# Filler products on the tensor engine, an emptier VectorE at both ends, and other groups of input statistics in an eight-layer attention kernel

### What is the reference?

```python
xn = layernorm(x)                       # x: 8 sequences x 512 x 128, float32
h = xn
for layer in range(8):                  # linear attention with elu + 1 feature maps, 16 heads of 8
    q, k, v = phi(h @ wq + bq), phi(h @ wk + bk), h @ wv + bv
    kv = einsum('bshd,bshm->bhdm', k, v)
    z = 1 / (einsum('bshd,bhd->bsh', q, k.sum(axis=1)) + 1e-6)
    h = ln(h + einsum('bshd,bhdm,bsh->bshm', q, kv, z) @ wo + bo, g1, be1)
    h = ln(h + gelu(h @ w1 + c1) @ w2 + c2, g2, be2)
s = ln(h, gf, bef)
e = expert with the largest probability for the mean of ln(xn) (8 experts, hidden size 64)
g = silu(gate * (relu(xn_ln @ W_down[e] + b_down[e]) @ W_up[e] + b_up[e]))
out = x + s * g
```

### What does the change do?

1. TensorE gets `pe_keep_busy`, products of two constants into a bank that nothing reads at that time: 8 ahead of the first fold, 5 behind the first state's transposes, 7 behind the columns' transpose, 11 inside period (0, 0) and 5 inside period (0, 1), there behind a new wait for `h1_s`.
2. The columns of gains and offsets go from VectorE to ScalarE (`act_cols`), the first layer's two affines to GpSimd (`pool_first_affines`).
3. The input's statistics go in groups (0), (1), (2, 3), (4), (5), (6, 7) in place of (0), (1), (2, 3, 4), (5), (6, 7), and their norms are issued at other places.
4. At the end sequence 4's gate goes from GpSimd to VectorE, which now has 4, 5, 6 and 7; for 4 and 5 the silu's result stays in its PSUM bank. Two small shift computations go from VectorE to GpSimd, the last reciprocal deviation is taken in two calls, and the stores' order is changed.

```diff
-        FIN_POOL, GATE_POOL = 6, 5
+        FIN_POOL, GATE_POOL = 6, 4
...
+        def pe_keep_busy(pe, products):
+            for _ in range(products):
+                nc.tensor.matmul(att_ps[:, 0, :], ident[:, :], centre[:, :], start=True, stop=True)
...
             pe.wait_ge(s["const_ready"], CONSTS_EARLY)
+            pe_keep_busy(pe, 8)
             pe.wait_ge(s["raw_a0"], 3 * 16)
...
-        STATS_GROUPS = [(0, 1), (1, 2), (2, 5), (5, 6), (6, 8)]
+        STATS_GROUPS = [(0, 1), (1, 2), (2, 4), (4, 5), (5, 6), (6, 8)]
...
-        def dve_cols(dve):
+        def act_cols(act):
...
+        def pool_first_affines(pool):
...
-            nc.scalar.activation(gate_tm[:, w, :, :], e_up_bank[i], ACT.Silu,
+            out = gate_tm[:, w, :, :] if w < GATE_POOL or w in tail_ps else e_up_bank[i]
+            nc.scalar.activation(out, e_up_bank[i], ACT.Silu,
                                  scale=gate_bc[:, w:w + 1]).then_inc(s["gated"], 1)
...
-        def dve_tail_shift(dve, first, last, calls):
+        def pool_tail_shift(pool, first, last, calls):
             c = slice(first * TT, last * TT + TT)
-            nc.vector.tensor_tensor(tl_m[:, c], tl_mv[:, c, 0], tl_r[:, c], ALU.mult).then_inc(s["tl_mr_s"], 1)
...
         def dve_gate_tail(dve, w):
-            bank = tail_ps[w]
...
+            if w in tail_ps:
+                bank, factor = tail_ps[w], gate_tm[:, w]
+                dve.wait_ge(s["fin_tail"], TT * (w - 5))
+            else:
+                bank, factor = e_up_bank[w], z_tm[:, w]
+                dve.wait_ge(s["fin_ready"], w + 1)
+            nc.vector.tensor_tensor(bank, factor, bank, ALU.mult).then_inc(s["gate_tail"], 1)
+            dve.wait_ge(s["gate_tail"], w - GATE_POOL + 1)
+            nc.vector.tensor_tensor(gate_tm[:, w], bank, x_tm[:, w], ALU.add).then_inc(y_ready[w], 1)
...
-                for w in (0, 1, 2, 3, 5, 6, 4, 7):
+                for w in (0, 1, 2, 4, 5, 3, 6, 7):
...
                 pe_fold_att_first(pe)
                 pe_state_transpose(pe, 0, 0)
+                pe_keep_busy(pe, 5)
                 pe.wait_ge(s["qk_ready"], 2)
                 pe_period(pe, -1, SEQS - 1)
                 pe_cols(pe)
-                pe_period(pe, 0, 0)
-                pe_period(pe, 0, 1, lambda: pe_fold_w1_first(pe))
+                pe_keep_busy(pe, 7)
+                pe_period(pe, 0, 0, lambda: pe_keep_busy(pe, 3), 4, 0, 4)
+
+                def first_fold():
+                    pe_fold_w1_first(pe)
+                    pe.wait_ge(s["h1_s"], 1)
+                pe_period(pe, 0, 1, first_fold, 2, 3, 0)
...
                 act_period(act, -1, SEQS - 1, None, lambda: act_rstd_x(act, 2))
+                act_cols(act)
                 act_xz(act, 2)
+                act_rstd_x(act, 3)
+                act_period(act, 0, 0)
                 act_xz(act, 3)
-                act_period(act, 0, 0)
...
-                act_tail_rstd(act, 3, S_F6, S_F7)
+                act_tail_rstd(act, 4, S_F7, S_F7)
...
-                def first_affines():
-                    dve_cols(dve)
-                    dve_affines(dve, 0)
-                dve_period(dve, 0, 0, None, None, first_affines)
-                dve_stats(dve, 3)
-                dve_period(dve, 0, 1)
+                dve_period(dve, 0, 0, None, None, lambda: dve_stats(dve, 3))
                 dve_shift_x(dve, 3)
                 dve_stats(dve, 4)
+                dve_period(dve, 0, 1)
...
-                final_gate(nc.vector, dve, 5)
-                final_residual(nc.vector, dve, 5)
-                dve_gate_tail(dve, 6)
-                dve_gate_tail(dve, 7)
+                for w in range(GATE_POOL, SEQS):
+                    dve_gate_tail(dve, w)
```

More of the change, by code:

```diff
@@ L154, in build @@
             z1n t1_ps z1hi_s z1lo_s up gelu down z2n
-            fin_in fin_rows y_a y_s zf_n last_c y_d fin_c fin_tail gate_tail fin_mul fin_ready out_sent
+            fin_in fin_rows y_a y_s zf_n last_c y_d fin_c fin_tail gate_tail fin_mul fin_ready fin_gated out_sent
             tl_st_s tl_mv_s tl_ln_s tl_r_s tl_mr_s tl_sh_s ew_scaled""".split()
@@ L158, in build @@
         y_ready, expert_in = ([sem(f"{n}{w}") for w in range(SEQS)] for n in ("y_ready", "expert_in"))
-        FIN_POOL, GATE_POOL = 6, 5
-        fin_gated = [sem("fin_gated_pool"), sem("fin_gated_dve")]
+        FIN_POOL, GATE_POOL = 6, 4
         LOADS_A, LOADS_B = 8 * 16, 8 * 16
@@ L480, in pe_ffn_cols @@
             nc.tensor.transpose(t_ps[:, 0:6], ffn_rows[0:6, :], ident[0:6, 0:6]).then_inc(s["ffn_cols_ps"], 1)
-        def dve_cols(dve):
-            dve.wait_ge(s["cols_ps"], 1)
+        def act_cols(act):
+            act.wait_ge(s["cols_ps"], 1)
             for i, (v, first, scale) in enumerate(((V_G1, 0, 1.0), (V_BE1, 0, 1.0 / D), (V_G2P, 1, 1.0), (V_BE2P, 1, 1.0 / D))):
[L485 to L490, removed]
+                nc.scalar.activation(layer_vecs[:, first:first + L, v:v + 1],
+                                     down_flat[:, i * L:(i + 1) * L].rearrange("p (v l) -> p l v", l=L), ACT.Identity,
+                                     scale=scale).then_inc(s["lv_ready"], 1)
+        def pool_first_affines(pool):
+            nc.gpsimd.memset(layer_vecs[:, 0, V_G2P:V_G2P + 1], 1.0).then_inc(s["lv_ready"], 1)
+            nc.gpsimd.memset(layer_vecs[:, 0, V_BE2P:V_BE2P + 1], 0.0).then_inc(s["lv_ready"], 1)
+            pool.wait_ge(s["lv_ready"], 6)
+            pool.sem_inc(s["pool_waited"], 1)
+            nc.gpsimd.tensor_copy(lv[:, :], layer_vecs[:, 0, :]).then_inc(s["aff_s"], 1)
+            pool.wait_ge(s["aff_s"], 1)
+            for out, g, be in ((aff_att, V_G2P, V_BE2P), (aff_ffn, V_G1, V_BE1)):
+                nc.gpsimd.tensor_scalar(out[:, :], centre[:, :], lv[:, g:g + 1], lv[:, be:be + 1],
+                                        ALU.mult, ALU.add).then_inc(s["aff_s"], 1)
         def dve_ffn_cols(dve):
@@ L810, in pe_bank_job, with pe_period @@
             return None
-        def pe_period(pe, l, b, between=None):
+        def pe_period(pe, l, b, between=None, behind_kvo=0, behind_queries=0, behind_state=0):
             p, att, ln1, ffn, ln2, proj, state = stages(l, b)
@@ L843, in pe_period @@
                 pe_kvo(pe, p)
+            if behind_kvo:
+                pe_keep_busy(pe, behind_kvo)
             if ffn:
@@ L853, in pe_period @@
                 pe_qn_transpose(pe, p)
+            if behind_queries:
+                pe_keep_busy(pe, behind_queries)
             if ffn:
@@ L859, in pe_period @@
                 pe_state_transpose(pe, p + 2, (b + 2) % SEQS)
+            if behind_state:
+                pe_keep_busy(pe, behind_state)
             if att:
@@ L1202, in build @@
         FIRST_LAST = UNITS - SEQS
-        tail_ps = {6: small_ps, 7: down_ps}
+        tail_ps = {6: small_ps[:, :, :], 7: down_ps[:, :, :]}
         def dve_h2_tail(dve, u):
@@ L1256, in dve_tail_stats @@
                 nc.vector.bn_aggr(tl_mv[:, slot * TT + t, :], tl_st[:, slot * TT + t, :]).then_inc(s["tl_mv_s"], 1)
-        def dve_tail_shift(dve, first, last, calls):
+        def pool_tail_shift(pool, first, last, calls):
             c = slice(first * TT, last * TT + TT)
-            nc.vector.tensor_tensor(tl_m[:, c], tl_mv[:, c, 0], tl_r[:, c], ALU.mult).then_inc(s["tl_mr_s"], 1)
-            dve.wait_ge(s["tl_mr_s"], calls)
-            nc.vector.tensor_tensor(tl_sh[:, c], ones[:, c], tl_m[:, c], ALU.subtract).then_inc(s["tl_sh_s"], 1)
+            pool.wait_ge(s["tl_r_s"], calls)
+            pool.sem_inc(s["pool_waited"], 1)
+            nc.gpsimd.tensor_tensor(tl_m[:, c], tl_mv[:, c, 0], tl_r[:, c], ALU.mult).then_inc(s["tl_mr_s"], 1)
+            pool.wait_ge(s["tl_mr_s"], calls)
+            nc.gpsimd.tensor_tensor(tl_sh[:, c], ones[:, c], tl_m[:, c], ALU.subtract).then_inc(s["tl_sh_s"], 1)
         def dve_final_norm(dve, w):
@@ L1269, in dve_final_norm @@
                                         ALU.mult, ALU.add).then_inc(s["zf_n"], 1)
-        def gated_by(w):
-            return (0, w) if w < GATE_POOL else (1, w - GATE_POOL)
         def pool_final_affine(pool, w, gain=True, bias=True):
@@ L1289, in gate_ready, with pool_final_gate @@
                 engine.wait_ge(s["gated"], w - TANH + 1)
[L1291 to L1300, removed]
+        def pool_final_gate(pool, w):
+            gate_ready(pool, w)
+            pool.wait_ge(s["fin_ready"], w + 1)
+            nc.gpsimd.tensor_tensor(gate_tm[:, w], gate_tm[:, w], z_tm[:, w], ALU.mult).then_inc(s["fin_gated"], 1)
+            pool.wait_ge(s["fin_gated"], w + 1)
+            nc.gpsimd.tensor_tensor(gate_tm[:, w], gate_tm[:, w], x_tm[:, w], ALU.add).then_inc(y_ready[w], 1)
         def dve_gate_tail(dve, w):
-            bank = tail_ps[w]
             gate_ready(dve, w)
[L1305 to L1308, removed]
+            if w in tail_ps:
[7 more added lines that the diff above has]
+            nc.vector.tensor_tensor(gate_tm[:, w], bank, x_tm[:, w], ALU.add).then_inc(y_ready[w], 1)
```

(40 more changed lines are left out.)

### Where does the old version spend its time?

How to read it: one execution, slowest core, us unless ns; L and a number is a source line. 1 busy time by engine, 2 the same in 40 slices (tenths; PEclk the granted TensorE clock), 3 DMA queues, 4 the chain that set the end, 5 groups by cost and what they waited for, 6 DMA issues and landing times.

```text
span 838.0 us, 19239 instructions
## 1 busy us (share of the span) xinstructions
PE 802.9 (96%) x5914; PEld 732.5 (87%) x5914; DVE 760.1 (91%) x2665; ACT 739.9 (88%) x1320; POOL 411.9 (49%) x396
## 2 busy tenths in 40 slices
PE   5899999999999999999999999999999999999993
PEld 3698899999999999999999999999999999988863
DVE  6999989989899899999899898998999899999987
ACT  4788999989998899988999899988999899988875
POOL 3444445444544454445444454544454454556778
PEclk9899999999999999999999999999999999999996
DMA  5110101000010100101010100101000000000002
GB/s 152 42 51 2 46 1 35 3 23 23 2 36 2 45 2 3 33 2 45 1 36 2 45 1 2 36 2 45 1 23 15 1 2 2 1 19 9 2 4 98
DMA packets 26264, 18.76 MB, mean 22 GB/s; under 512 B 4354, under 2 KB 22195, under 8 KB 26164
## 3 DMA queue, kind: packets, MB, share of 16 engines
q1 hardware_dynamic: 25300, 16.95, 7.1%
q10 hardware_dynamic: 864, 0.59, 0.2%
HBM read 15.43 MB, written 2.10 MB: 21 GB/s over the span
## 4 chain that ended last, share of the span: by engine, by line
PE 79%; DVE 9%; ACT 6%; issue 3%; POOL 1%; DMA 1%; SPq 1%; POOLq 0%; DVEq 0%; ACTq 0%
PE down_ps L764 21%; PE att_ps L725 6%; PE small_ps L695 6%; PE up_ps L754 5%; PE up_ps L756 5%; PE up_ps L755 5%; PE t_ps L673 4%; PE t_ps L732 4%; PE kq_ps L685 3%; PE kq_ps L686 3%; PE kq_ps L687 3%; DVE z_lo L1052 3%; ACT z_hi L919 2%; PE up_ps L716 2%; PE small_ps L703 2%
## 5 line engine op out<-in xcount | busy, mean ns | idle before, releaser
L764 PE MATMUL down_ps<-w_use,hid 128*128 128x128 f32 x2048 | 259.4, 275 | 0.7 <-ACT hid L870 0.7
L764 PEld LDWEIGHTS down_ps<-w_use,hid 128*128 128x128 f32 x2048 | 244.0, 192 | 2.2 <-ACT hid L870 1.8
L1070 POOL TENSOR_TENSOR res_ffn<-z_tm,g_ffn 128x512 f32<-128x512 f32 x64 | 81.8, 1278 | 235.5 <-DVE k_e L1183 230.8
L1059 POOL TENSOR_TENSOR res_att<-z_tm,g_att 128x512 f32<-128x512 f32 x64 | 82.4, 1288 | 153.3 <-DVE h L1010 142.5
L870 ACT ACTIVATE hid<-up_ps 128x512 f32<-128x512 f32 x192 | 113.8, 594 | 19.1 <-PE up_ps L756 11.7
L1022 DVE BATCH_NORM_STATS2 st<-h 128x6 f32<-128x128 f32 x504 | 107.4, 276 | 0.1
L925 ACT ACTIVATE z_tm<-h,shift,rstd 128x128 f32<-128x128 f32 x248 | 102.2, 486 | 1.5 <-DVE shift L1039 1.5
L1073 POOL TENSOR_TENSOR res_ffn<-res_ffn,ffn_row 128x512 f32<-128x512 f32 x64 | 84.0, 1313 | 5.0
L754 PE MATMUL up_ps<-z_hi,w_hi 128*128 128x512 f32 x192 | 86.1, 448 | 0.2
L1062 POOL TENSOR_TENSOR res_att<-res_att,att_row 128x512 f32<-128x512 f32 x64 | 82.3, 1286 | 5.0
L685 PE MATMUL kq_ps<-w_kq_hi,zq_hi 128*128 128x256 f32 x256 | 82.0, 320 | 1.5 <-DVE zq_lo L963 1.5
(11 more groups left out here) (224 smaller groups left out, 1960.4 us busy)
## 6 DMA issues: line engine op xcount, KB each, us to landing
raw_w<-in_L_attn_W SPq DMA_DIRECT2D x15, 256.0 KB, 4.4
out_y<-gate_tm SPq DMA_DIRECT2D x8, 256.0 KB, 2.1
bias_bc<-in_L_attn_c SPq DMA_DIRECT2D x7, 256.0 KB, 4.2
x_tm<-in_L_attn_x SPq DMA_DIRECT2D x3, 512.0 KB, 7.6
raw_rows<-in_L_attn_be SPq DMA_DIRECT2D x15, 64.0 KB, 4.0
raw_g<-in_L_attn_g SPq DMA_DIRECT2D x14, 64.0 KB, 3.2
x_tm<-in_L_attn_x SPq DMA_DIRECT2D x2, 256.0 KB, 3.5
raw_rows<-in_L_attn_bo SPq DMA_DIRECT2D x8, 64.0 KB, 3.5
```

The lines of the kernel that those rows point to most:

```text
L764: last = nc.tensor.matmul(down_ps[:, t, :], hid[:, j, t * P:(t + 1) * P], w2_use[:, j, :], start=(j == 0), stop=(j == FC - 1))
```

### What were the times without the change?

| what | us |
|---|---|
| median of three runs (lowest, highest) | 839.96 (839.2, 841.47) |
| the profiled execution: time, span | 839.73, 838.0 |
| TensorE, VectorE, ScalarE, GpSimd busy | 802.9, 760.1, 739.9, 411.9 |
| `centre` written by GpSimd | from 1.94 for 0.45 |
| TensorE's first product | starts at 5.59 |
| TensorE busy in 15 to 20, 20 to 25, 25 to 30 | 1.81, 4.80, 3.19 |
| mean granted clock of TensorE in the same three stretches | 0.84, 0.50, 0.98 |
| last product of the experts done | 826.6 |
| VectorE's columns, memsets and affines of the first layer | from 19.84 to 21.11 |

### What did the forecast say?

The middle was taken as bound by TensorE and untouched, so the head's gain arrives whole. From 839.96 us, 4.5 for the head and 2.0 for the end came off: 833.5 us, range 830.5 to 837.

### What happened to the run time?

New time over old: 0.9958, so close to no change.

The kernel takes 836.59 us (median of six runs, 835.8 to 838.57) against 840.0 for the kernel before on the same chip. The ratio is 0.9958 with a 95% interval of 0.9947 to 0.9969, so 3.4 us faster. The profiled run is the slowest of the six, 838.57 us with a span of 836.8, and it must not be read as the typical one; its mean granted clock is 0.988, that of the other five 0.991 or 0.992.

The account below looks back on a forecast made before the run.

Parts of the forecast that it names:

- clearly faster: Whole kernel: faster than before, chance 0.89, against 0.08 for within 0.3% and 0.03 for slower.
- The head: Start of the kernel: fillers raise TensorE's clock and VectorE's first statistics shrink, 4.5 us less, arriving whole.
- The end: Kernel's end: GpSimd loses two 1.26 us passes, VectorE a 1.19 us shift; both finish near 832.7, 2.0 us less.
- The first two projections, 2.2 us.: Head, TensorE: both on the chain at slow spacing; twelve steps each at 0.12 instead of 0.21 us save 1.1 each.
- About 0.7 us near 36 us.: Head, near 36 us: transposes and attention product gain 0.7 us from TensorE's full clock level.
- The smaller group does not wait.: Head, VectorE before the first key map: two thirds of 2.42 us statistics, no 1.19 us wait; about 1.5 us.
- The full level before the first projection.: Head, TensorE: fillers from about 2.4 us on prevent long idling, so the full clock level comes before the first projection.
- The way to the other side: Head: fillers leave the clock low and run before ready work; head loses about 4 us, 842 us; slower 0.03.

### Why the prediction held in its range, and where its head went wrong

The forecast was 833.5 us with a range of 830.5 to 837, and clearly faster. Measured were 836.6 and, in a second set of runs, 836.2 (ratios 0.9958 and 0.9955). The direction is right and the range holds it near its upper edge, but of the 6.5 us forecast 3.4 to 3.8 came. (The head's terms add up to 4.7 us, 2.2 + 1.0 + 0.7 + 1.5 less 0.7, and were entered as 4.5.)

**The main cause of what was gained.** It is two things, told apart by leaving parts of the change out. With only the end changed the kernel took 838.5 us against 840.0, 1.5 us less. The other 2.3 us, down to 836.2, need the filler products and VectorE's lighter entry together: the fillers without that entry took 839.6, and everything without the fillers took 839.5 (ratio 0.999, beside 839.8 for the kernel before).

The chains of waits say why neither does much alone. `k_phi`, the first key map, needs two things: the first key and query product of TensorE, and the statistics of the next group of sequences, which stand ahead of it in VectorE's and ScalarE's lists. In the trace of the kernel before the chain runs through the second of them:

```profile
5.74 6.62 DMA x_tm<-in_L_attn_x
...
12.38 2.43 DVE st_x L375 x12
...
17.03 0.69 DVE k_phi L1190
```

With everything changed but the fillers, and the input landing early, it runs through the first, at the slow 0.21 us a step:

```profile
12.50 0.21 PE kq_ps L694
...
13.60 0.61 ACT k_e L904
...
15.89 0.69 DVE k_phi L1198
```

With both, the projection is out of the way (ScalarE starts `k_e` at 11.96), and the chain runs through the shorter statistics:

```profile
5.75 5.16 DMA x_tm<-in_L_attn_x
...
10.94 1.66 DVE st_x L380 x8
...
14.55 0.69 DVE k_phi L1210
```

The last two traces, in which the input landed within 0.15 us of each other, are the fair pair for the fillers: 1.34 us up to `k_phi`, 0.93 from there to the first unit's `z1_hi` (ScalarE's copy of the transposed state that opens a unit's feed-forward part), and 1.99 from there to the second unit's, where the clock fell to 0.50 without them. The medians put it at 2.9 us. For VectorE's entry the traces show 1.0 us (statistics 0.77 shorter, their aggregates 0.26). The runs did not separate the groups of statistics from the columns and affines that left VectorE, nor the fillers from the new wait for `h1_s` that comes with them.

**The end: one gate off GpSimd, shifts off VectorE, 2.0 us forecast.** The mechanism is as forecast. The traces give 1.83 us from the last unit's `z1_hi` to the end of the span, and 1.88 for the end alone; the medians give 1.5. GpSimd and VectorE end at the same time. The last gate itself is ready 2.55 us earlier, and 0.7 us go again between it and the end of the span: in the new order of the stores three of them (3, 6, 7) are sent after the last gates, 2.0 us of DMA traffic, where it was two (4, 7) with 1.4. The forecast had no term for the stores.

**The head: 4.5 us forecast, 2.3 measured by the medians.** The best trace of the changed kernel (span 834.0 us, the clock full from the first projection on) has the first unit's `z1_hi` at 33.36 us against 35.79 before. Of these 2.43 us, 1.44 are an input that landed earlier in that execution (VectorE's statistics start at 10.94 against 12.38) and 1.0 the shorter statistics; from `k_phi` to `z1_hi` it is 18.81 us against 18.76. Terms of the sum failed, not the sign:

- "The first two projections, 2.2 us." The forecast put both on the chain of waits. Both did run at the full level in the best trace. But the first one was not on the chain of the trace that the forecast read, as the rows above show: there the input's landing and VectorE's statistics were, so its 1.1 us could not come off that trace. It is on the chain only where the input lands early. The second one was on the chain, and its gain went into waiting. From the first `g_sb` (the product of keys and state, copied by VectorE) to the third state's `zq_lo` (the low part of the state that the next projection reads) VectorE takes 8.57 us before (19.64 to 28.21), and 8.95 in the best trace (17.17 to 26.12), although the projection beside it took 1.2 us less. In the trace before TensorE's projection is the path in that stretch, in the best trace it is VectorE's list from 17.25 to 27.59 us, but for short waits:

```profile
17.45 0.79 DVE st_x L380 x4
...
19.77 0.69 DVE den L1179
...
25.99 0.22 DVE mv_x L384 x2
```

  VectorE's list lost the first affines, but sequence 4's statistics, which left the first group, stand in it now, beside a shift that had stood after it. With 12 more `bn_stats` put on VectorE in that stretch their 2.33 us stood in the chain as a whole, and the kernel took 841.2 us. What the full level is worth in the second projection differs with what stands beside it: with nine of its twelve steps at the slow level it cost 0.35 us in one trace, and with all of them slow and slow fillers behind them 1.1 in another.
- "About 0.7 us near 36 us." From the first to the second unit's `z1_hi` it is 13.00 us before and 13.02 with the fillers and the full clock: nothing. Before, the chain runs through the transposes and the attention product from 37.16 to 39.52, as the forecast had it; with the full clock it leaves them and runs through VectorE's list (34.59 to 40.48).
- "The smaller group does not wait." It does. The forecast took VectorE's 1.19 us for a wait for sequence 4's input. The idle time stands ahead of the first statistics of the group, sequence 2's, whose load both groups need: VectorE waited 0.83 us in one run and 2.15 in another. The 1.0 us of statistics and aggregates is what is sure; the rest varies with the landing of a DMA.
- "The full level before the first projection." This is right, in each trace with fillers. What the forecast left out is that the clock can fall again behind TensorE's waits for `k_phi` and `g_sb`. It did so in one of two traces of the changed kernel (838.57 us, the only one of its eleven runs with a mean clock under 0.991), after 2.32 and 1.13 us of idle time, and in the trace with 12 more `bn_stats`, after 1.02 and 1.12 us; it stayed full in the best trace after 1.00 and 1.14. So the length of these waits did not decide it alone.

The Trainium skill, in "TensorE: Matmul & The Clock Gate", Part 1, states that the slow level is the default and that activity lifts it, and that the point of the change differs from run to run of one kernel. The traces agree with both: a step of the first projection took 0.12 us with the fillers ahead of it and 0.21 before, and two executions of one kernel, with the clock full in one head and fallen in the other, had 834.0 and 836.8 us of span.

**The way to the other side** was that the fillers leave the clock low and stand in front of ready work. No run did this to the degree feared, but its second half is real: ten fillers more behind the columns held a ready product back by 1.4 us, and the kernel, with mean clocks of 0.992 or 0.993 in all of its runs, gained nothing (836.17 against 836.16).

### What carries over to other kernels?

Before a filler is priced, ask which engine the stretch hangs on: a faster clock is worth only what TensorE has on the path, and the rest of the saving turns into waiting for VectorE. Where a step waits for two engines, relieving one of them alone brings little: fillers and VectorE's lighter entry were worth 0.4 us and nothing alone, and 2.3 us together. Before a term is booked, look up whether its rows stand in the chain of waits; the first projection's did not. Where one execution can lose its clock or get its input later than the next, look at the clocks and times of all runs before explaining a trace; here the profiled run was the one that had gained nothing in its head.

### What did the hardware show that was not expected?

- An input DMA issued at the same time (5.74 us) let VectorE's statistics start between 10.80 and 11.52 us in five of the eight traces, and between 12.28 and 12.55 in three, the changed kernel being in both groups. Between its two traces this made 1.6 us of span and the clock 1.1, together more than most parts of the change.
- The granted clock of the windows is 1.00 at the head of the traces without fillers, and a step of the projection takes 0.21 us there as at a clock of 0.50. The length of a step is the safer sign.
- A small operation on VectorE that runs beside GpSimd's passes can take several times its length: the shift of 128x8 took 1.19 us on VectorE before, 128x4 of the same line 0.16, and 128x8 0.21 on GpSimd after. The long one ended within 0.03 us of the GpSimd pass beside it (814.71 and 814.68). What held it is not shown.
- A delay of 2.33 us on VectorE cost 5 us in the median and 4.3 in the profiled run, where TensorE idled 3.85 us and ran its next projection at 0.21 us a step and not 0.12.
